# Batch-end tasks of attention in the middle of the following round, and the first two RWKV mixings made in the first expert layer

**Profiler page.** How to read it: one execution, slowest core, us unless ns; L and a number is a source line. 1 busy time by engine, 2 the same in 40 slices (tenths; PEclk the granted TensorE clock), 3 DMA queues, 4 the chain that set the end, 5 groups by cost and what they waited for, 6 DMA issues and landing times. The chain is left out here.

```text
span 638.6 us, 9542 instructions
## 1 busy us (share of the span) xinstructions
PE 480.2 (75%) x2835; PEld 305.6 (48%) x2835; DVE 443.2 (69%) x1149; ACT 297.2 (47%) x413; POOL 216.8 (34%) x204
## 2 busy tenths in 40 slices
PE   6778878887596998486788687686459889999940
PEld 3423344343335555132344353343249778889940
DVE  1757687766475675389999999999966664444425
ACT  2578768574220221367666566477252322223214
POOL 1630020202143111134444445744633545323323
PEclk9959999898696999598998988999759889999985
DMA  6588626000230000320000000000403567777635
GB/s 200 167 223 205 149 69 149 1 1 1 61 153 0 2 1 1 102 73 0 1 1 1 0 1 9 21 6 5 153 25 101 150 198 220 219 209 212 213 108 140
DMA packets 38567, 56.68 MB, mean 89 GB/s; under 512 B 6877, under 2 KB 27229, under 8 KB 38501
## 3 DMA queue, kind: packets, MB, share of 16 engines
q1 hardware_dynamic: 33876, 49.78, 27.9%
q0 software_dynamic: 2272, 4.71, 2.1%
q10 hardware_dynamic: 2368, 1.59, 0.9%
HBM read 45.58 MB, written 11.54 MB: 89 GB/s over the span
## 5 line engine op out<-in xcount | busy, mean ns | idle before, releaser
L1294 PE MATMUL sc<-xe,w_now 128*128 128x128 f32 x624 | 82.1, 288 | 8.0 <-DVE xe L1710 3.9
L1294 PEld LDWEIGHTS sc<-xe,w_now 128*128 128x128 f32 x624 | 76.9, 201 | 11.1 <-issue 5.9
L285 POOL TENSOR_TENSOR rstd<-var_e,m_half 128x4 f32<-128x4 f32 x12 | 13.7, 1138 | 172.1 <-DVE var_e L267 172.1
L1134 POOL TENSOR_TENSOR num<-sum_ev,prods 128x512 f32<-128x512 f32 x32 | 40.6, 1267 | 78.7 <-issue 31.6
L1188 POOL DMA_INDIRECT y_rows<-y_out,place x39 | 37.4, 959 | 86.0 <-DVE y_out L1734 84.5
L1422 ACT ACTIVATE sil<-sc 128x512 f32<-128x512 f32 x39 | 23.3, 597 | 90.3 <-PE sc L1294 87.7
L1710 DVE TENSOR_SCALAR xe<-sc,dom 128x128 f32<-128x128 f32 x39 | 13.7, 350 | 63.3 <-PE sc L1283 60.4
L1240 PE MATMUL tail<-lent,num 128*128 128x128 f32 x256 | 38.9, 302 | 21.0 <-DVE num L1506 14.0
L480 PE MATMUL sc<-q_st,k_st 72*128 72x512 bf16 (+3 forms) x256 | 48.4, 324 | 6.1 <-DMA k_st<-k_split 5.0
L1227 PE MATMUL sc<-mix_v,lent 128*128 128x512 f32 x64 | 36.4, 652 | 20.0 <-DVE prods L1488 19.6
L1240 PEld LDWEIGHTS tail<-lent,num 128*128 128x128 f32 x256 | 34.8, 209 | 29.9 <-DVE num L1506 19.5
(11 more groups left out here) (237 smaller groups left out, 1034.2 us busy)
## 6 DMA issues: line engine op xcount, KB each, us to landing
w_now<-in_w SPq DMA_DIRECT2D x39, 512.0 KB, 4.0
k_st<-k_split SPq DMA_DIRECT2D x32, 96.0 KB
x_in<-x_sorted SPq DMA_DIRECT2D x39, 65.5 KB, 2.4
q_st<-q_split SPq DMA_DIRECT2D x16, 144.0 KB
w_all<-in_w SPq DMA_DIRECT2D x8, 256.0 KB, 5.3
q_split<-part SPq DMA_DIRECT2D x4, 384.0 KB, 3.9
k_split<-part SPq DMA_DIRECT2D x4, 384.0 KB, 4.9
q_st<-q_split SPq DMA_DIRECT2D x16, 96.0 KB
```

The lines of the kernel that those rows point to most:

```text
L1134: nc.gpsimd.tensor_tensor(num[:, n % CT, :], sum_ev[n % 2][:, :], prods[n % 2][:, 1, :], ALU.add)\
L1294: ins = pe.matmul(to[:, f * P:(f + 1) * P], w_now[w][:, lo + f * P:lo + (f + 1) * P], xe[u][:, :], start=True, stop=True)
```

**Old kernel.**

| | before |
| --- | --- |
| time, median of 3 | 637.69 us (636.47 to 639.28) |
| profiled execution, its own time | 640.47 us |
| profiled execution, span | 638.6 us |
| TensorE (PE) busy | 480.2 us, 75% |
| VectorE (DVE) busy | 443.2 us, 69% |
| ScalarE (ACT) busy | 297.2 us, 47% |
| GpSimd (POOL) busy | 216.8 us, 34% |

**Task.**

```python
x = layernorm(x + attn(x))      # 16 heads of 8+4 features, causal, scores clipped to +-80, softmax, @ W_O
x = layernorm(x + experts0(x))  # top 2 of 8 (128 -> 64 -> 128, silu(x W1) * (x W3) @ W2), and 2 shared
x = layernorm(x + rwkv(x))
x = layernorm(x + experts1(x))  # top 2 of 8 (128 -> 512 -> 128) on x + dom[e]

def rwkv(x):
    # curr: x shifted by one position (row 0 is zero); prev: x shifted the other way
    mix = lambda eps: eps * curr(x) + (1 - eps) * prev(x)
    R, K, V = mix(EPS_R) @ Wr.T + br, mix(EPS_K) @ Wk.T + bk, mix(EPS_V) @ Wv.T + bv
    e, eu = exp(clip(W + K)), exp(clip(U + K))
    A, B = shift(cumsum(e * V)) + eu * V, shift(cumsum(e)) + eu
    return (sigmoid(R) * A / B) @ Wo.T + bo
```

**Patch.** In attention the three tasks of a batch end come one round later and stand in the middle of the round: on TensorE behind the first two value steps, on ScalarE between the second and third exponential, on VectorE with residual and statistics behind the second clipping and the norm's application at the round's end. The group task goes behind the round's fourth scores. The norm task of the third batch comes behind the last round. For RWKV, the mixings of batches 0 and 1 are made in the first expert layer, their buffers being shared with attention's early ones. TensorE's waits for the routing constants and for W_O halved go to where these are used, W_O is halved behind the third tile, and VectorE's set-up for routing goes behind its second tile. `SOON` is 2.

```diff
+        mix = [{q: sb(f"mix_{q}{u}", [P, S]) for q in "kvr"} for u in range(2)]
...
+        SOON = 2
...
+        def scale_on_scalar(act, scaled, b):
+            if b:
+                act.wait_ge(mixed, 3 * b)
+            for q in "krv":
+                nc.scalar.mul(scaled[q][:, :], x_pad[:, b, 2:S + 2], 1.0 - MIX[q]).then_inc(scaled_ready, 1)
+        def mix_on_vector(dve, scaled, b):
+            for k, q in enumerate("krv"):
+                dve.wait_ge(scaled_ready, 3 * b + k + 1)
+                nc.vector.scalar_tensor_tensor(mix[b % 2][q][:, :], x_pad[:, b, 0:S], MIX[q], scaled[q][:, :],
+                                               ALU.mult, ALU.add).then_inc(mixed, 1)
...
-            cos = sb("cos", [P, S], ctx=one)
-            sin = sb("sin", [P, S], ctx=one)
+            cos = mix[0]["k"]
+            sin = mix[0]["v"]
...
-            ra = sb("ra", [P, S], ctx=one)
-            rb = sb("rb", [P, S], ctx=one)
-            rot = sb("rot", [P, S], ctx=one)
-            res = [sb(f"res{k}", [P, S], ctx=one) for k in range(3)]
+            ra = mix[0]["r"]
+            rb = mix[1]["k"]
+            rot = mix[1]["v"]
+            res = [mix[1]["r"]] + [sb(f"res{k}", [P, S], ctx=one) for k in range(1, 3)]
...
+            AFTER = {"out": GB + 2, "project": GB + 3, "norm": GB + 4}
...
             def extras_of(q):
-                for what, after in (("out", GB + 1), ("project", GB + 2), ("norm", GB + 3)):
+                for what, after in AFTER.items():
                     b = (q - after) // GB
                     if q >= after and (q - after) % GB == 0 and b < B - 1:
                         return [(what, b)]
                 return []
             def tasks_of(q):
-                return ([("group", q - 2)] if q >= 2 else []) + extras_of(q)
+                return extras_of(q) + ([("group", q - 2)] if q >= 2 else [])
             TAIL_ORDER = [x for q in range(GROUPS) for x in tasks_of(q)]
             BANK_OF = {x: held[q % 2] for q in range(GROUPS) for x in tasks_of(q)}
-            LAST_TASKS = [("group", GROUPS - 2), ("group", GROUPS - 1), ("out", B - 1), ("project", B - 1), ("norm", B - 1)]
+            LAST_TASKS = [*extras_of(GROUPS), ("group", GROUPS - 2), ("group", GROUPS - 1), ("out", B - 1), ("project", B - 1), ("norm", B - 1)]
             for what, k in LAST_TASKS:
                 BANK_OF[what, k] = held[k % 2] if what == "group" else held[GROUPS % 2]
             TAIL_ORDER = TAIL_ORDER + LAST_TASKS
...
                     pe.wait_ge(tail_read[1], tails_before(what, k))
                     if what == "group":
                         pe.wait_ge(pv_read, k + 1)
+                    elif k < B - 1:
+                        pe.wait_ge(pv_read, k * GB + AFTER[what] - 1)
+                    if what == "group":
                         for t in range(TB):
                             ins = pe.transpose(to[:, t * P:(t + 1) * P], o_feat[:, AT_OF[t] * P:(AT_OF[t] + 1) * P],
                                                ident[:, :])
...
@@ -526,15 +548,15 @@
                     if q >= 1:
                         values(q - 1, 0)
                         values(q - 1, 1)
+                    for what, k in extras_of(q):
+                        tail_task(what, k)
                     scores(4 * q + 2)
+                    scores(4 * q + 3)
                     if q >= 2:
                         tail_task("group", q - 2)
-                    scores(4 * q + 3)
                     if q >= 1:
                         values(q - 1, 2)
                         values(q - 1, 3)
-                    for what, k in extras_of(q):
-                        tail_task(what, k)
                 for kb in range(TB):
                     values(GROUPS - 1, kb)
                 for what, k in LAST_TASKS:
...
-                for q in range(GROUPS):
-                    if q >= 2:
-                        keep_sums(q - 2)
-                    for m in range(4 * q, 4 * q + 4):
-                        exponentials(m)
+                def keep_extras(q):
                     for what, b in extras_of(q):
                         if what == "out":
                             keep_turned(b)
                         if what == "norm":
                             keep_features(b)
+                for q in range(GROUPS):
+                    if q >= 2:
+                        keep_sums(q - 2)
+                    for m in range(4 * q, 4 * q + 2):
+                        exponentials(m)
+                    keep_extras(q)
+                    for m in range(4 * q + 2, 4 * q + 4):
+                        exponentials(m)
                 keep_sums(GROUPS - 2)
+                keep_extras(GROUPS)
                 keep_sums(GROUPS - 1)
                 keep_turned(B - 1)
                 keep_features(B - 1)
...
                 for q in range(GROUPS):
                     clip_and_mask(4 * q)
-                    for what, b in extras_of(q - 1):
+                    clip_and_mask(4 * q + 1)
+                    for what, b in extras_of(q):
                         if what == "project":
-                            apply_norm(b)
-                    clip_and_mask(4 * q + 1)
+                            add_residual(b)
+                            norm_stats(dve, 1, all_steps[b])
                     clip_and_mask(4 * q + 2)
                     if q >= 2:
                         normalise(q - 2)
                     clip_and_mask(4 * q + 3)
                     for what, b in extras_of(q):
                         if what == "project":
-                            add_residual(b)
-                            norm_stats(dve, 1, all_steps[b])
+                            apply_norm(b)
                 normalise(GROUPS - 2)
                 normalise(GROUPS - 1)
...
+            scaled = {q: sb(f"scaled_early_{q}", [P, S], ctx=two) for q in "kvr"}
...
                         softmax_part(b + 1)
                     if b:
                         keep_features(b - 1)
+                        if b - 1 < SOON:
+                            act.wait_ge(tail_read[2], b * TAIL_USES[2])
+                            scale_on_scalar(act, scaled, b - 1)
                 keep_features(B - 1)
...
                     if b + 1 < B:
                         weigh(b + 1)
+                    if b >= 2 and b - 2 < SOON:
+                        dve.wait_ge(tail_read[2], (b - 1) * TAIL_USES[2])
+                        mix_on_vector(dve, scaled, b - 2)
                 residual_on_vector(dve, 2, B - 1, 0)
...
-            mix = [{q: sb(f"mix_{q}{u}", [P, S], ctx=three) for q in "kvr"} for u in range(2)]
             scaled = {q: sb(f"scaled_{q}", [P, S], ctx=three) for q in "kvr"}
...
                 def output(n):
                     b, c = n // CT, n % CT
                     if c == 0:
+                        pe.wait_ge(half_ready, 1)
                         pe.wait_ge(tail_read[3], b)
                     pe.wait_ge(y_ready, n + 1)
...
                     pe.wait_ge(chosen_ready, b + 1)
+                    pe.wait_ge(ld_ids, 6 * 16)
                     picks = chosen[:, :, :].rearrange("p t e -> p (t e)")
                     n = TB * E8
                     pe.matmul(pv[:, n:2 * n], before_tri[:, :], picks, start=True, stop=True)
                     pe.matmul(pv[:, 2 * n:3 * n], one_row[:, :], picks, start=True, stop=True).then_inc(counts_ready, 1)
                 pe.wait_ge(ld_gate, 2 * 16)
-                pe.wait_ge(ld_ids, 6 * 16)
-                pe.wait_ge(half_ready, 1)
                 for n in range(NTILE):
                     project(n)
...
                 act.wait_ge(setup, 2)
-                def scale(b):
-                    if b:
-                        act.wait_ge(mixed, 3 * b)
-                    for q in "krv":
-                        nc.scalar.mul(scaled[q][:, :], x_pad[:, b, 2:S + 2], 1.0 - MIX[q]).then_inc(scaled_ready, 1)
...
-                scale(0)
-                nc.scalar.mul(w_half[:, :, :], w_out[:, :, :], 0.5).then_inc(half_ready, 1)
                 for n in range(NTILE):
                     tile(n)
+                    if n == 2:
+                        nc.scalar.mul(w_half[:, :, :], w_out[:, :, :], 0.5).then_inc(half_ready, 1)
                     b = batch_at(n, SCALE_AT)
-                    if b is not None:
-                        scale(b)
+                    if b is not None and b >= SOON:
+                        scale_on_scalar(act, scaled, b)
...
                 def interpolate(b):
-                    if b >= 2:
-                        dve.wait_ge(v_ready, (b - 1) * CT)
-                    for k, q in enumerate("krv"):
-                        dve.wait_ge(scaled_ready, 3 * b + k + 1)
-                        nc.vector.scalar_tensor_tensor(mix[b % 2][q][:, :], x_pad[:, b, 0:S], MIX[q], scaled[q][:, :],
-                                                       ALU.mult, ALU.add).then_inc(mixed, 1)
+                    dve.wait_ge(v_ready, (b - 1) * CT)
```

(20 more changed lines are left out.)

**Effect.** Run time went down by 1.3%.

The changed kernel takes 629.82 us, the median of 4 runs (627.82 to 631.18), beside 638.27 us for the kernel before in the same runs (636.47 to 639.28): a ratio of 0.9868, 95% interval 0.9831 to 0.9905, so 8.45 us less where 12.7 had been forecast. Run again it took 629.38 us beside 638.76 us. The traced execution took 627.82 us, its fastest; the traced one of before took 640.47 us, 2.2 us over its median. The two traces thus differ by more than the kernels do (12.65 us beside 8.45), and the difference of a stretch between them is not simply a share of the 8.45 us.

The account below looks back on a forecast made before the run. No engine is full in attention, where hand-offs set the pace; VectorE paces RWKV. Terms 8 - 0.7 + 3.9 - 0.3 + 1.8 = 12.7 us took 637.7 to 625 us, range 618.5 to 631.5.

Parts of the forecast that it names:

- Waits at the batch ends: Attention: TensorE's 14.6 us of waits at three batch ends, avoided by moving tasks mid-round; a little over half returns, 8 us.
- The statistics in mid-round hold the probabilities: Attention: residual and statistics, still on VectorE between two clippings of one round, delay the probabilities; no separate size given.
- One norm task past the last round: End of attention: one norm task moves behind the last round, giving back about 0.7 us.
- Entry of RWKV: RWKV's entry: without routing constants and first mixing in front, TensorE starts near 262.3 us, not 266.19; 3.9 us won.
- Second batch's mixing off VectorE: RWKV, paced by VectorE: the second batch's three mixing operations leave its path, 1.8 us won.
- Early mixings in the first expert layer: First expert layer: two mixings fit VectorE's idle time; ScalarE's scaling may push a SiLU back, costing some 0.3 us.
- the forecast's way to end slower: ScalarE's second scaling starves the expert layer while mid-round statistics stall attention: about 642 us; chance of slower 0.03.

**Why the forecast held, and where its largest term was wrong.**

The forecast of 625 us was a sum of five terms, 12.7 us in all; 8.45 us were measured (629.82 us, ratio 0.9868). By the times the main cause of the gain is attention: with the attention part alone the kernel took 630.69 us beside 637.93, 7.2 us less, with the RWKV part alone 634.66 us, 3.3 us less. In attention TensorE's clock is worth more than the waits that the change removes. With the tasks left in their old places and only spare matmuls put into TensorE's stalls the kernel took 631.90 us beside 638.76, nearly as much less. And of the 4.65 us by which attention is shorter in the trace (120.71 to 116.06 us), 3.1 us are one round that no longer runs at the lower clock; the waits, with what their new places cost, make up the other 1.5 us (0.8 and 0.9 won at the first two batch ends, 0.2 lost at the third). The forecast had 7.3 us for attention, 8 less 0.7, and did not know of the clock: that this made good two fifths of that term is luck.

- **Waits at the batch ends, 8 us: this step failed.** It added TensorE's waits in front of the out, project and norm tasks, 14.6 us, and kept a little over half. But a stall was mostly refunded in the following round. In a plain round, one without a task, 6.58 us long, TensorE's value steps wait about 1.04 us for VectorE's last clip of the round before, and ScalarE stands 1.46 us for scores. A stall at a round's end let VectorE finish clipping, so the next round ran without that wait, in 5.15 us. Four rounds with a batch end took 29.40 us, four without any task 26.32 us (with the tasks of the first three batches left out, every full round took 6.58 us). So a batch end cost 3.1 us, not the 4.9 us of its waits, and in the new places it costs 2.3 us: 0.8 us won. What it still costs is read from the trace: the tasks now stand between the value steps and the third scores, with 0.5 us of TensorE each for out and norm and 1.0 us for project, and 0.3 us go to a longer wait in the norm's round.
- **What the forecast left out.** At the second batch end TensorE stood for 2.27 us in front of the norm task, its granted clock fell from 2.4 to 1.2 GHz, and the round behind it took 8.23 us in place of 5.15. (Behind the same wait at the first batch end the clock stayed up and the round took 5.15 us; what decides between the two stays open.) With the stall filled by matmuls that compute nothing used, the clock stayed up and the round took 5.15 us. That 3.1 us, with 1.7 us at the third batch end, is what filling won in attention. The change has the first, where the wait is now 1.35 us, and not the second: the last round's value steps still take 3.94 us, behind a wait of 2.75 us, where with filled stalls they took 2.36. It is not safe: in a second trace of the changed kernel the clock fell behind that wait of 1.35 us, which cost 1.6 us, and was lower behind the last round too, which cost 1.4; attention took 119.06 us in place of 116.06 (120.71 before). The Trainium skill, page "TensorE: Matmul & The Clock Gate", section "A second HAM failure mode: psum-queue depth-cycling", tells of a kernel whose TensorE, idle for short times between groups of matmuls, goes to and fro between the two clock levels. The trace agrees in part: 0.64 of full clock over the round of 8.23 us and 1.00 over the next, but 1.00 as well over the round behind the first batch end.
- **The statistics in mid-round hold the probabilities: right, but small.** The value steps of the next round wait 1.35 us in place of 1.04 us.
- **One norm task past the last round, 0.7 us given back: about right.** It was the third batch's. From the start of round 13 to the last copy of sums, the stretch of the third batch end, it took 29.2 us before and 29.4 us after: that batch end lost 0.2 us, where the first won 0.8, so 1.0 us is given back.
- **Entry of RWKV, 3.9 us: right in the trace.** First matmul 1.04 us behind the last features in place of 4.84. With the mixings put back into RWKV and only the waits moved, entry to VectorE's first clip takes 8.78 us, against 11.64 before and 7.44 with both: 2.9 us are the waits, 1.3 us the first mixing, by single traces (the same code took 10.91 to 11.69 us in four traces with the old entry, 7.44 to 8.06 in three with the new).
- **Second batch's mixing off VectorE, 1.8 us: right.** The step with it went from 6.61 to 4.81 us; the routing set-up, put behind the second tile, gives back 0.4 us.
- **Early mixings in the first expert layer, 0.3 us given back: they cost nothing that can be seen.** The layer took 89.4 to 90.7 us in three traces with them and 89.6 to 91.3 in five without. As in the forecast's way to end slower, ScalarE's second scaling did wait 4.46 us for VectorE's first mixing and held two SiLUs back, but in the shadow of the 4.63 us output matmuls on TensorE.

Times and traces do not share the gain out alike. The RWKV terms are 5.5 us in the trace, more than attention's 4.65, but the RWKV part alone took 634.66 us beside 637.93, 3.3 us, and on top of the attention part it adds about 1 us (629.82 and 629.38 against 630.69), within what the intervals leave open. With attention it is the other way round: 4.5 us in the trace of its part alone, 7.2 in the time, and the 2.7 us between them are not explained. The two parts alone add up to 10.5 us, the whole gives 8.45. The rest behind RWKV, where nothing was changed, took 174.2 to 175.0 us in four traces with the RWKV part and 173.2 to 173.8 in three without; the trace of before, of an execution 2.2 us over its median, has 177.0. So some 1 us of the RWKV part may be given back there; why was not tried and stays open.

**What to carry to other kernels.**

Don't add up the rows of a wait: ask what the next stage would have waited for anyway, by comparing the length of whole rounds, stalled and following, with a plain one. Where TensorE stands still between bursts, look at the granted clock of the round behind the stall as well as at the stall, since the slow round can cost more than the wait (3.1 us behind 2.27 here). A few spare matmuls in a stall are a cheap test of which of the two it is.

**What was not expected of the hardware.**

One stall of 2.27 us at the first batch end left the clock at 1.00, and a stall of the same length at the second was followed by a round at 0.64. In the changed kernel 1.35 us of waiting was followed by the lower clock in one execution and not in the other. The Trainium skill, page "TensorE: Matmul & The Clock Gate", section "What's actually happening", says of the rise of the clock at a kernel's start that its place differs between runs of one kernel. The two traces show such a difference for a fall in mid-kernel, 116.06 and 119.06 us of attention. VectorE's pace is the opposite: all 31 steps of RWKV's clips agree within 0.01 us between the two traces of the changed kernel.
